# Four stacked cross-attention and feed-forward layers: the scores' PSUM buffer handed over in two halves of eight heads

**Profile.** The page is one execution under the profiler, slowest core; times in us unless marked ns, Lnnn a source line. Parts: engine busy times, 40 slices in busy tenths (PEclk is TensorE's granted clock), DMA queues, the critical chain, the costliest instruction groups (busy, mean ns, idle before and its releaser), DMA issues. The chain is left out here.

```text
span 2803.3 us, 65888 instructions
## 1 busy us (share of the span) xinstructions
PE 2291.2 (82%) x23798; PEld 1665.6 (59%) x23798; DVE 1564.6 (56%) x4193; ACT 1410.4 (50%) x2147; POOL 960.1 (34%) x1041
## 2 busy tenths in 40 slices
PE   5887873479997799979999998899778887179992
PEld 3554552369997455557777775555545555169882
DVE  4788885234443788732222224899768887323332
ACT  4665651123332577744455444777656665034441
POOL 4457664414444222200000000122112455735444
PEclk8999886689999899979999999999979998589996
DMA  3322221046665344446200000333213333157777
GB/s 104 97 88 74 86 77 55 31 126 205 208 208 159 91 121 119 119 154 297 122 0 0 0 0 25 100 103 104 84 50 84 102 94 97 52 179 225 215 215 223
DMA packets 180687, 315.05 MB, mean 112 GB/s; under 512 B 27985, under 2 KB 102745, under 8 KB 179482
## 3 DMA queue, kind: packets, MB, share of 16 engines
q1 hardware_dynamic: 116658, 152.24, 18.8%
q10 hardware_dynamic: 46528, 123.96, 13.4%
q0 software_dynamic: 17280, 35.95, 3.8%
HBM read 221.60 MB, written 112.59 MB: 119 GB/s over the span
## 5 line engine op out<-in xcount | busy, mean ns | idle before, releaser
L1866 DVE TENSOR_REDUCE mx<-psS 128x16 f32<-128x1024 f32 x256 | 312.7, 1222 | 199.0 <-PE psS L1350 194.7
L768 POOL DMA_INDIRECT yg<-ysb,yidx x284 | 275.5, 970 | 400.1 <-DVE ysb L2326 207.4
L1361 PEld LDWEIGHTS psT<-ident,work 128*128 128x128 f32 x2048 | 240.0, 148 | 171.1 <-ACT work L889 90.4
L1350 PE MATMUL psS<-kexp,qT 64*64 64x512 f32 x2048 | 289.0, 634 | 46.5 <-DVE work L1868 26.8
L897 ACT ACTIVATE work<-psT 128x1024 f32<-128x1024 f32 x256 | 261.0, 1020 | 129.4 <-PE psT L1361 122.9
L1868 DVE TENSOR_TENSOR work<-psS,mx 128x1024 f32<-128x1024 f32 x256 | 313.5, 1224 | 8.8
L1361 PE MATMUL psT<-ident,work 128*128 128x128 f32 x2048 | 290.0, 287 | 33.0 <-ACT work L889 19.3
L889 ACT ACTIVATE work<-work 128x1024 f32<-128x1024 f32 x256 | 269.6, 1053 | 88.5 <-DVE work L1868 65.3
L558 POOL TENSOR_TENSOR ve<-mv,eps 128x4 f32<-128x4 f32 x81 | 16.2, 200 | 816.7 <-DVE mv L1800 816.1
L1719 PEld LDWEIGHTS psY<-w_ffn,work 128*128 128x128 f32 x1988 | 244.9, 192 | 11.2 <-issue 3.2
L1719 PE MATMUL psY<-w_ffn,work 128*128 128x128 f32 x1988 | 246.0, 276 | 2.8 <-DVE ysb L2326 1.3
(11 more groups left out here) (259 smaller groups left out, 4287.2 us busy)
## 6 DMA issues: line engine op xcount, KB each, us to landing
w_ffn<-in_wmoe ACTq DMA_DIRECT2D x71, 578.0 KB
w_ffn<-in_wmoe ACTq DMA_DIRECT2D x71, 576.0 KB
xg<-in_pads SPq DMA_DIRECT2D x8, 4356.0 KB
rawd<-raw ACTq DMA_DIRECT2D x64, 512.0 KB
vsum<-rawd SPq DMA_DIRECT2D x128, 256.0 KB
xin<-xg SPq DMA_DIRECT2D x142, 132.0 KB
ctxT<-in_ctxT SPq DMA_DIRECT2D x64, 256.0 KB
kexp<-kT SPq DMA_DIRECT2D x1016, 16.0 KB
```

The source lines that it names most:

```text
L768: e.indirect_dma_start(out=yg, out_offset=bass.IndirectOffsetOnAxis(ap=yidx[:, b, t:t + 1], axis=0), in_=ysb[:, b, t, :], in_offset=None, ...
L1350: m = e.matmul(psS[64 * half:64 * half + 64, 512 * k:512 * k + 512], qT[64 * k:64 * k + 64, b, c:c + SEQ], kexp[64 * k:64 * k + 64, b, :, ...
L1361: m = e.transpose(psT[:, r * P:(r + 1) * P], sc[:, s % 2, 2 * r:2 * r + 2, :].rearrange("p a b -> p (a b)"), ident[:, :])
L1866: e.tensor_reduce(mx[:, :], src, AX, ALU.max).then_inc(s_max, 1)
```

**Timings so far.**

- time, median of 3: 2807.76 us (2800.88 to 2811.54)
- the profiled execution: 2805.07 us, span 2803.3 us
- PE, DVE, ACT, POOL busy: 82%, 56%, 50%, 34% of the span
- maximum, DVE, 256 times: 312.7 us busy, 1222 ns each
- subtraction, DVE, 256 times: 313.5 us busy, 1224 ns each
- score matmuls, PE, 2048 times: 289.0 us busy, 634 ns each, overlapping
- fourth layer's attention, 2010 to 2370 us: PE 289.83 us, DVE 286.83 us busy of 360 us

**Computes.**

```python
qh = _split_heads(q @ Wq.T + bq)
kh = _split_heads(k @ Wk.T + bk)
vh = _split_heads(v @ Wv.T + bv)
scale = 1.0 / np.sqrt(Dh)
scores = jnp.einsum('bhqd,bhkd->bhqk', qh, kh) * scale
scores = jnp.where(mask == 0, jnp.float32(-1000000000.0), scores)
probs = jax.nn.softmax(scores, axis=-1)
attn = jnp.einsum('bhqk,bhkd->bhqd', probs, vh)
concat = attn.transpose(0, 2, 1, 3).reshape(q.shape[0], q.shape[1], E)
return concat @ Wo.T + bo
...
x = x + jnp.tanh(g_xattn[0]) * _L0_xattn_ref(_layernorm(x, axis=-1), ctx_1024, ctx_1024, ...)
x = x + jnp.tanh(g_ffn[0]) * _L0_ffn_ref(_layernorm(x, axis=-1), ...)
...
```

**Modification.** Scores, maximum and subtraction of a tile are each done in two halves of eight heads (one PSUM bank each). TensorE waits for the release of one bank, writes it and signals it, and then does the same with the other. VectorE takes the maximum and the subtraction of one bank, signals its release, and goes on to the other. The counts of s_ps, s_max and s_sub double. The exponential still waits for both halves. The matmuls are the same, in another order; VectorE's two instructions of a tile become four of half the width.

```diff
             def exps(lay, i, u, s):
...
-                e.wait_ge(s_sub, val(i, u, LT, K0 + lay * TILES + s + 1))
+                e.wait_ge(s_sub, val(i, u, 2 * LT, K0 + lay * 2 * TILES + 2 * s + 2))
                 e.activation(sc[:, s % 2], sc[:, s % 2], ACT.Exp).then_inc(p_ok, 1)
...
-                e.wait_ge(s_sub, val(i, u, LT, K0 + lay * TILES + s))
                 masked = lay in (1, 2)
                 if masked:
 
                     if s == 0:
                         e.wait_ge(m_ok, 1 if lay == 1 else val(i, u, 1, 2))
-                e.sem_inc(s_go, 1)
-                if masked:
-                    for half in range(2):
-                        for k in range(2):
+                for k in range(2):
+                    e.wait_ge(s_sub, val(i, u, 2 * LT, K0 + lay * 2 * TILES + 2 * s + k - 1))
+                    e.sem_inc(s_go, 1)
+                    if masked:
+                        for half in range(2):
                             rows_ = slice(64 * k, 64 * k + 64)
                             m = negm[rows_, 0, 0, 0:1, :] if lay == 1 else negm[rows_, b, half, s:s + 1, :]
                             e.matmul(psS[64 * half:64 * half + 64, 512 * k:512 * k + 512], ident16[rows_, rows_],
                                      m.broadcast_to([64, PAIRS, SEQ]), start=True, stop=False)
-                for half in range(2):
-                    for k in range(2):
+                    for half in range(2):
                         c = s * P + half * SEQ
                         m = e.matmul(psS[64 * half:64 * half + 64, 512 * k:512 * k + 512], qT[64 * k:64 * k + 64, b, c:c + SEQ],
                                      kexp[64 * k:64 * k + 64, b, :, c:c + SEQ], start=not masked, stop=True)
-                m.then_inc(s_ps, 1)
+                    m.then_inc(s_ps, 1)
...
-                return col.rearrange("p (a b) -> p a b", b=1).broadcast_to([P, H, SEQ])
+                return col.rearrange("p (a b) -> p a b", b=1).broadcast_to([P, PAIRS, SEQ])
...
-                n = val(i, u, LT, lay * TILES + s + 1)
-                e.wait_ge(s_ps, val(i, u, LT, K0 + lay * TILES + s + 1))
-
                 e.wait_ge(t_ps, val(i, u, LT, K0 + lay * TILES + s - 1))
-                src = v3(psS[:, :], H)
-                e.tensor_reduce(mx[:, :], src, AX, ALU.max).then_inc(s_max, 1)
-                e.wait_ge(s_max, n)
-                e.tensor_tensor(sc[:, s % 2], src, over_keys(mx[:, :]), ALU.subtract).then_inc(s_sub, 1)
+                for k in range(2):
+                    n = lay * 2 * TILES + 2 * s + k + 1
+                    at = slice(PAIRS * k, PAIRS * k + PAIRS)
+                    src = v3(psS[:, 512 * k:512 * k + 512], PAIRS)
+                    e.wait_ge(s_ps, val(i, u, 2 * LT, K0 + n))
+                    e.tensor_reduce(mx[:, at], src, AX, ALU.max).then_inc(s_max, 1)
+                    e.wait_ge(s_max, val(i, u, 2 * LT, n))
+                    e.tensor_tensor(sc[:, s % 2, at, :], src, over_keys(mx[:, at]), ALU.subtract).then_inc(s_sub, 1)
```

More of the change, by code:

```diff
@@ L353, in spread_k @@
                 if lay > 0 and i is None and u == 0:
-                    sp.wait_ge(s_ps, K0 + lay * TILES)
+                    sp.wait_ge(s_ps, K0 + lay * 2 * TILES)
                 for h in range(H // 2 if lay == 0 and i is None and u == 0 else H):
@@ L831, in k_out @@
                 if i is not None or u >= 2:
-                    e.wait_ge(s_ps, val(i, u - 1, LT, K0 + lay * TILES))
+                    e.wait_ge(s_ps, val(i, u - 1, 2 * LT, K0 + lay * 2 * TILES))
                 kw = {} if lay in (0, 2) else {"bias": vec[:, (1 if lay == 1 else 4):(2 if lay == 1 else 5)]}
@@ L878, in q_out @@
                 if i is not None or u >= 2:
-                    e.wait_ge(s_ps, val(i, u - 1, LT, K0 + lay * TILES))
+                    e.wait_ge(s_ps, val(i, u - 1, 2 * LT, K0 + lay * 2 * TILES))
                 elif u == 0 and lay > 0:
-                    e.wait_ge(s_ps, K0 + lay * TILES)
+                    e.wait_ge(s_ps, K0 + lay * 2 * TILES)
                 kw = {} if lay in (0, 2) else {"bias": vec[:, (8 if lay == 1 else 9):(9 if lay == 1 else 10)]}
```

**Outcome.** New time over old: 1.0071, so slower.

The changed kernel takes 2823.3 us (median of 7, 2813.8 to 2835.16) where the kernel before takes 2807.27 us. The ratio is 1.0071 with a 95% interval of 1.0052 to 1.009: some 20 us slower by the ratio, 16 by the medians. Forecast were 2773 us, with a range of 2730 to 2825, and a faster kernel. The time lies just inside the slow end of the range, and the change went the other way.

The account below looks back on a forecast made before the run. The prediction saw no full engine where the change acts: TensorE and VectorE take turns on a single score buffer. Its terms, -50 - 10 + 25 = -35 us, gave 2773 us, with a range of 2730 to 2825.

Parts of the forecast that it names:

- the cost of a half: VectorE's maximum and subtraction: about 695 ns per 512-column pass against 1224 over 1024, 85 us more busy time over 256 tiles.
- the size of the gain: Score-buffer handover: some 50 of TensorE's 70.0 us of waiting go, plus 10 us of VectorE's latency in the routed attentions.
- the share of the cost that reaches the end: VectorE in the first, third and fourth attention: a quarter to a third of its added 85 us, 25 us, reaches the path.
- when TensorE is the late one, little changes: Score matmuls of tiles where TensorE comes late: all go out together as before, with little change and no term in the sum.
- The counter-case: VectorE bounds the routed and third attention; most of 85 us lands against a gain of 50, about 2840 us; slower 0.15.

**Why the prediction was wrong.**

**The main cause.** VectorE's work on a tile grew by more than the early release won back, and part of VectorE's work stands on the path, because VectorE has little slack in the attentions. Four instructions of 683 and 691 ns take 2735 ns from the first start to the last end of a tile, where two of 1222 and 1224 took 2480: 0.255 us x 256 = 65 us. With VectorE's halves kept and only the early release undone, the kernel took 1.52% more than before. With the halves on TensorE's side alone it took 0.2% more. The difference, 1.3% or some 37 us, is the price of VectorE's halves. The early release, which the changed kernel has over the first of these runs, gives back 0.8%, 23 us. 6 + 37 - 23 = 20 us is the measured loss of 0.71%; these parts are differences of the same ratios, so that they add up proves nothing. They are rough: the intervals leave 23 to 52 us for the price and 8 to 38 us for the gain, and the 6 us of TensorE's side are barely clear of zero. One run supports the account by itself: with one maximum over both banks and only the subtraction in halves, VectorE's way grew by 0.06 us in place of 0.255, and the loss was gone (ratio 1.0001).

**Right: the cost of a half.** An instruction over 512 columns was put at 695 ns, and they took 683 and 691. The forecast of 85 us more busy time was a sum of durations, though, and the second half's maximum starts 0.09 us before the first half's subtraction is recorded as ended; what came was 52 us of busy time (1564.6 to 1616.8) and 65 us until the last release. The Trainium skill, page "Perfetto Trace Analysis", section "Optimizing Scalar/DVE Operations", puts the overhead of a VectorE instruction on PSUM at about 125 ns of engine time; two more a tile would make 64 us by that, an estimate, and the measured 65 us until the last release agree, while the busy time as a whole grew by 52.

**The step that failed most: the size of the gain.** Some 60 us were forecast, because most of TensorE's 70.0 us of waiting for the subtraction would go and VectorE could start at once on the first bank. The wait did go, down to 23.0 us, and the gain was 23 us. Neither engine came through the handover sooner.

TensorE did not finish sooner. When it writes the first bank early it uses half of its array and then stands until VectorE releases the second, and the second bank's 1.27 us begin only then. Its last matmul ended 1.41 us after the last subtraction in the median of 110 such handovers, and 1.42 us with the release in one piece. The wait had turned into busy time: against the run with the early release undone, the idle time ahead of the scores fell by 98.5 us while the tiles' matmuls stretched by 74 us, and against the kernel before it fell by 62.6 us while they stretched from 318 to 412 us.

VectorE did not start at once. The first bank was ready 0.29 us after the last subtraction in place of 1.42, but VectorE had layer norms or other steps to do first in 90 of the 110 handovers, and its next maximum started 1.54 us after the subtraction, as in the kernel before. In the kernel before, those steps already covered most of the time in which TensorE writes: VectorE's idle time in all 117 handovers that TensorE took up at once was only 47 us, and it fell to 20 us. The rest of VectorE's 199 us before the maxima lay at the start of an attention or in tiles for which TensorE itself came later, and an early release does nothing for these.

**The second step that failed: the share of the cost that reaches the end.** The prediction let 25 us of 85 reach it, because the rest was to fill idle time. 37 us of 65 did. One more VectorE instruction behind the release of every tile, in the otherwise unchanged kernel, added 77 us of busy time and cost 34 us, that is 44%, so busy time alone accounts for some 0.44 x 52 = 23 of the 37 us, an estimate. The remaining 14 us fit the later last release, on which ScalarE's exponential waits (its wait for the subtraction rose from 65.3 to 100.5 us) and after that the transposes. A later release can cost by itself: with TensorE's order changed and VectorE's two instructions left whole, a release of two counts made the subtraction end 18 us later over all tiles and the kernel 15 us slower than a release of one, with no more busy time. How the 37 us divide was not run by itself and stays open. VectorE stood idle for 199 us before the maxima, but it does the layer norms, updates and router steps of later chunks in its own order, and a delay there moves the next release. Its idle time in one place was not spare time in another. The same section of the Trainium skill says that breaking up instructions may let work complete sooner where VectorE isn't saturated but causes bubbles on other engines. The early release did that here and was worth 23 us, yet with VectorE at 77 to 86% of the attention windows before the change, the price of the halves was higher.

**Nearly right: "when TensorE is the late one, little changes".** This was put at nothing, and TensorE's side alone (bank by bank, VectorE whole) cost about 6 us. Of the 55 us between the forecast change of -35 us and the measured +20, some 37 are thus the gain, 12 the share of the cost, and 6 this.

**The counter-case** was that VectorE becomes the bound in the first, third and fourth attention and most of the added 85 us outweighs a gain of 50, for 2840 us. Its direction came true and its sizes did not: 37 us landed, against a gain of 23. Nor were these the attentions that lost most: in the profiled executions the second, which it left out and in which TensorE was the busiest engine, grew by 13.1 us, the first and the third by 7.1 and 7.2, and the fourth got shorter.

**What to carry to other kernels.**

A handover in halves lets the producer start early but not finish early: it ends one half's work behind the last release, and if half the work takes as long as the whole on its engine (here 1.27 us, since both banks' matmuls ran side by side), the producer wins nothing on that tile. The consumer wins only if it is ready for the first half when that comes; look in its timeline at what it does between two tiles, for that work may already cover the producer's time. Price the gain by when the last half is done and when the consumer starts, not by the wait that disappears from the profile. Do not price the consumer's extra instructions by its idle time: here, on an engine some 80% busy with an in-order mixture of jobs, 44% of added busy time behind the release reached the end, and 57% (37 of 65 us) of added time in front of it. And look for the form with the fewest extra instructions: cutting only the last step, the subtraction, cost a quarter as much release time, and the kernel was no slower than before, though no faster.

**What the runs showed of the hardware.**

- Matmuls on the four 64 x 64 parts of the array start 3 to 4 ns apart in the masked attentions (6 to 7 ns in the first) and run together, so the eight of a tile, of 589 ns each, end within 1.05 us. Two parts alone need the same 1.05 us for their four. The Trainium skill, page "TensorEngine Tiling (Array Packing)", section "Key Properties", says that tiles operate independently; the trace agrees. Busy time of such a group rises when fewer run together, without any of them being slower.
- With a semaphore release of two counts at once from VectorE's subtraction, the wait in front of it was issued as an instruction of its own: 0.11 in place of 0.03 us between maximum and subtraction, and a ratio of 1.0074 in place of 1.002 for the kernel.
- Waiting in front of the second bank on a release that had already come cost nothing that could be measured (1.002 against 1.0024), although where TensorE had stood waiting, the two banks' first matmuls started 154 ns apart in the median, at most 250, in place of 20.
